# One-hot lookups of an embedding tower: high halves copied to PSUM in the first set, and three more tables by 256-column products for the last two tiles

**Trace summary.** The page is one execution under the profiler, slowest core; times in us unless marked ns, Lnnn a source line. Parts: engine busy times, 40 slices in busy tenths (PEclk is TensorE's granted clock), DMA queues, the critical chain, the costliest instruction groups (busy, mean ns, idle before and its releaser), DMA issues.

```text
span 386.5 us, 12629 instructions
## 1 busy us (share of the span) xinstructions
PE 338.9 (88%) x5551; PEld 270.7 (70%) x5551; DVE 207.6 (54%) x488; ACT 171.8 (44%) x346; POOL 280.6 (73%) x285
## 2 busy tenths in 40 slices
PE   1899998899998699999996899979997495988976
PEld 0677776678886488878884687858885374876765
DVE  1999985687474556396553556385442311232431
ACT  3688461556154524274243614256144513461531
POOL 6878787777777777777777777777777777777500
PEclk9999999999999899999999699999999577899999
DMA  7992466433332223342333233342222222222100
GB/s 139 237 237 54 129 213 220 112 77 97 85 81 61 73 78 81 80 109 79 76 78 82 56 78 81 80 106 52 49 56 55 53 56 56 51 54 58 49 3 3
DMA packets 18643, 33.59 MB, mean 87 GB/s; under 512 B 8111, under 2 KB 8751, under 8 KB 18589
## 3 DMA queue, kind: packets, MB, share of 16 engines
q0 software_dynamic: 8704, 17.84, 19.1%
q1 hardware_dynamic: 9454, 14.88, 14.0%
q10 hardware_dynamic: 432, 0.07, 0.1%
HBM read 32.77 MB, written 0.01 MB: 85 GB/s over the span
## 4 chain that ended last, share of the span: by engine, by line
PE 67%; POOL 15%; issue 7%; DMA 6%; ACT 4%; DVE 1%; SPq 0%; ACTq 0%; DVEq 0%
PE found L367 17%; PE found L369 16%; POOL gathered L344 15%; PE gram L402 10%; PE acc L444 8%; PE turned L388 6%; PE acc L454 6%; DMA gathered<-in_tbl,index_all 4%; PE acc L427 2%; ACT zpairs L627 2%; DMA table<-in_tbl 1%; ACT embed L595 1%; PE acc L376 1%; ACT dense_t L654 0%; DVE low L777 0%
## 5 line engine op out<-in xcount | busy, mean ns | idle before, releaser
L344 POOL DMA_INDIRECT gathered<-in_tbl,index_all x272 | 279.5, 1028 | 83.4 <-issue 81.1
L797 DVE TENSOR_SCALAR onehot<-ids_row,row_no 125x512 fp32r<-125x512 int32 (+1 forms) x290 | 130.8, 496 | 14.0 <-PE found L369 13.3
L367 PE MATMUL found<-onehot,high 125*128 125x512 f32 x290 | 126.7, 437 | 4.1 <-DVE onehot L797 4.0
L369 PE MATMUL found<-onehot,low 125*128 125x512 f32 x290 | 116.5, 402 | 0.0
L367 PEld LDWEIGHTS found<-onehot,high 125*128 125x128 f32 x290 | 56.1, 193 | 15.7 <-DVE low L777 4.7
L402 PEld LDWEIGHTS gram<-embed 128*32 128x32 f32 x4096 | 46.3, 112 | 24.6 <-issue 22.5
L388 PE MATMUL turned<-ident,gathered 128*128 128x128 f32 x272 | 44.3, 283 | 21.7 <-DMA gathered<-in_tbl,index_all 19.1
L369 PEld LDWEIGHTS found<-onehot,low 125*128 125x128 f32 x290 | 56.5, 195 | 9.0
L402 PE MATMUL gram<-embed 128*32 128x27 f32 x4096 | 54.7, 198 | 8.5 <-issue 3.7
L388 PEld LDWEIGHTS turned<-ident,gathered 128*128 128x128 f32 x272 | 33.0, 144 | 35.4 <-DMA gathered<-in_tbl,index_all 23.5
L819 DVE COPY_PREDICATED slots<-mask,gram 128x192 f32<-128x192 int32 x32 | 11.9, 373 | 82.6 <-ACT slots L621 79.2
(11 more groups left out here) (44 smaller groups left out, 185.5 us busy)
## 6 DMA issues: line engine op xcount, KB each, us to landing
ids_row<-in_one_hot_ids SPq DMA_DIRECT2D x27, 256.0 KB, 3.7
gathered<-in_tbl,index_all POOLq DMA_INDIRECT x272, 2.6
table<-in_tbl SPq DMA_DIRECT2D x8, 448.0 KB
w1p<-in_w_pairs SPq DMA_DIRECT2D x1, 768.0 KB
dense_t<-in_x_t SPq DMA_DIRECT2D x1, 768.0 KB, 8.4
table<-in_tbl SPq DMA_DIRECT2D x1, 560.0 KB
w<-in_w_top SPq DMA_DIRECT2D x1, 512.0 KB
table<-in_tbl SPq DMA_DIRECT2D x8, 52.0 KB
```

The costliest lines, as they stand in the source:

```text
L344: nc.gpsimd.indirect_dma_start(gathered[:, tile % 2, r, :], None, tables[GATHERED[r]], bass.IndirectOffsetOnAxis(ap=index_all[:, tile, r:r ...
L367: nc.tensor.matmul(found[q % 2][:], high[k][:, c, :], columns, start=(c == 0), stop=False)
L369: nc.tensor.matmul(found[q % 2][:], low[k][:, c, :], columns, start=False, stop=(c == CHUNKS[k] - 1)).then_inc(onehot_used, 1)
L797: nc.vector.tensor_scalar(onehot[:, step % RING, :], ids, row_no[0:OH_K, row:row + 1], None, ALU.is_equal).then_inc(onehot_ready, 1)
```

**Timings so far.**

| what | before |
|---|---|
| median of three runs | 386.92 us |
| profiled execution: own time / span | 388.3 / 386.5 us |
| busy PE / PEld | 338.9 (88%) / 270.7 (70%) us |
| busy DVE / ACT / POOL | 207.6 (54%) / 171.8 (44%) / 280.6 (73%) us |
| 272 gathers on POOL: busy, mean of one, idle before them | 279.5 us, 1028 ns, 83.4 us (81.1 of it issue) |
| a gather between 355 and 365 us, and the issue before it | 0.94 and 0.30 us |
| first and last gather begin at | 2.82 and 364.00 us |
| products of a chunk: high half, low half (512 columns) | 437 and 402 ns (mean) |
| subtraction of VectorE for a low half | 1.22 us for 8 chunks, nine in all, from 8.95 to 46.42 us |

**Reference program.**

```python
e = jnp.stack([tbl_f[ids[:, f]] for f in range(26)], axis=1)     # 26 lookups per sample
sd = jnp.einsum('bfd,bd->bf', e, dense)
ss = jnp.einsum('bfd,bgd->bfg', e, e)
pairs = ss[:, iu, ju]                                              # upper triangle, k=1
h = jnp.concatenate([dense, sd, pairs, dense], axis=1)
h = jnp.maximum(h @ W_top1 + b_top1, 0.0)                          # 607 -> 512
h = jnp.maximum(h @ W_top2 + b_top2, 0.0)                          # 512 -> 256
y = h @ W_top3                                                     # 256 -> 1
```

**Change tried.** In the first set ScalarE copies eight chunks of each high half also into the two PSUM banks of `gram`, and VectorE's subtraction reads them there, in two halves of four chunks; ScalarE no longer makes one one-hot for each of six tables, and VectorE makes them all. Tables 4, 8 and 9 (1250 rows each) are no longer gathered for tiles 14 and 15: they are loaded into the place of used halves, split, and looked up by 30 steps of 256 columns, 24 of them in the gaps of pair 6 and six in place of one `stay_busy`. Each of the two tiles then has four groups of gathers in place of five.

```diff
-ONE_HOT = (2, 12, 17, 18, 19, 20, 24, 25, 0)
...
+SETTLED = (2, 12, 17, 18, 19, 20, 24, 25, 0)
+LATE = (4, 8, 9)
+ONE_HOT = SETTLED + LATE
 CHUNKS = (8,) * 8 + (10,)
+LATE_CHUNKS = 10
...
-GATHERED = tuple(f for f in range(F) if f not in ONE_HOT)
-NO, NG = len(ONE_HOT), len(GATHERED)
+GATHERED = tuple(f for f in range(F) if f not in ONE_HOT) + LATE
+NO, NG, N_LATE = len(SETTLED), len(GATHERED), len(LATE)
...
+ALL_STEPS = STEPS * NB + LATE_CHUNKS * N_LATE
...
+LAST_GROUPS = (4, 4, 3, 3)
...
+LAST_TWO = NT - 2
...
+LATE_GAPS = {"turn_a0": 2, "turn_a1": 2, "turn_a2": 2, "turn_a3": 2, "turn_a4": 2, "gram_a0": 1, "gram_a1": 1,
+             "turn_b0": 2, "turn_b1": 2, "turn_b2": 2, "turn_b3": 2, "turn_b4": 2, "gram_b0": 1, "gram_b1": 1}
+LAST_STEPS = 6
...
-        high = [sb(f"high{k}", [OH_K, CHUNKS[k], D], F32R) for k in range(NO)]
-        low = [sb(f"low{k}", [OH_K, CHUNKS[k], D], F32R) for k in range(NO)]
...
+        high, low = [None] * (NO + N_LATE), [None] * (NO + N_LATE)
+        def halves(k, stack):
+            high[k] = sb(f"high{k}", [OH_K, CHUNKS[k], D], F32R, stack)
+            low[k] = sb(f"low{k}", [OH_K, CHUNKS[k], D], F32R, stack)
...
+        for k in range(N_EARLY, NO):
+            halves(k, ctx)
+        with ExitStack() as early:
+            for k in range(N_EARLY):
+                halves(k, early)
...
+        with ExitStack() as arrival:
+            late_table = [sb(f"late_table{e}", [OH_K, LATE_CHUNKS, D], F32, arrival) for e in range(N_LATE)]
+        for e in range(N_LATE):
+            low[NO + e] = sb(f"low{NO + e}", [OH_K, LATE_CHUNKS, D], F32R)
+        for e in range(N_LATE):
+            high[NO + e] = sb(f"high{NO + e}", [OH_K, LATE_CHUNKS, D], F32R)
...
+            def load_late(e):
+                sp.wait_ge(onehot_used, done_with(LATE_CHUNKS * (e + 1)))
+                load_table(sp, NO + e)
...
-            sp.wait_ge(onehot_used, STEPS)
             sp.dma_start(w2[:], w_top2.rearrange("(k p) h -> p k h", p=128)).then_inc(weights_loaded, 16)
...
-            for q in range(NO + N_IDS, NO * NB):
+            for q in range(NO + N_IDS, NO * NB + N_LATE):
                 load_ids(q)
+                e = q - (NO * (NB - 1) + N_IDS)
+                if 0 <= e < N_LATE:
+                    load_late(e)
...
-                for g in range(N_GROUPS):
-                    group = N_GROUPS * tile + g
+                for g in range(len(groups_of(tile))):
...
+                        if q < NO or q >= NO * NB:
                             pe.wait_ge(low_ready, k + 1)
...
+                    pe.wait_ge(onehot_ready, step + 1)
+                    wide = SET if q < NO * NB else PAIR
+                    nc.tensor.matmul(found[q % 2][:, 0:wide], high[k][:, c, :], onehot[:, step % RING, 0:wide],
                                      start=(c == 0), stop=False)
-                    nc.tensor.matmul(found[q % 2][:], low[k][:, c, :], columns,
-                                     start=False, stop=(c == CHUNKS[k] - 1)).then_inc(onehot_used, 1)
+                    nc.tensor.matmul(found[q % 2][:, 0:wide], low[k][:, c, :], onehot[:, step % RING, 0:wide],
+                                     start=False, stop=(c == chunks_of(k) - 1)).then_inc(onehot_used, 1)
...
-                        if v >= NP - 2:
+                        if v == NP - 2:
+                            look_up(ALL_STEPS - LAST_STEPS, ALL_STEPS)
+                        elif v > NP - 2:
                             stay_busy(5)
...
-                nc.scalar.copy(high[k][:], table[k][:, 0:CHUNKS[k], :]).then_inc(high_ready, 1)
+                if k >= NO:
+                    act.wait_ge(onehot_used, done_with(LATE_CHUNKS * (N_LATE + k - NO + 1)))
+                source = table[k][:, 0:CHUNKS[k], :] if k < NO else late_table[k - NO][:]
+                nc.scalar.copy(high[k][:], source).then_inc(high_ready, 1)
+            def copy_high(k):
+                if k > 0:
+                    act.wait_ge(low_ready, k)
+                act.wait_ge(high_ready, k + 1)
+                for i in range(2):
+                    ins = nc.scalar.copy(gram[i][0:OH_K, :].rearrange("p (c d) -> p c d", d=D),
+                                         high[k][:, 4 * i:4 * i + 4, :].bitcast(F32))
+                ins.then_inc(high_copied, 1)
...
                         act.wait_ge(onehot_used, table_end(q))
+                        if q >= NO * NB:
+                            act.wait_ge(fixed_placed, NT - 4)
+                            nc.scalar.copy(fixed[:, q - NO * NB, 2], found[q % 2][:, 0:PAIR]
+                                           ).then_inc(lookup_kept, 1)
+                            continue
...
+            def place_late(tile):
+                act.wait_ge(lookup_kept, NO * NB + N_LATE)
+                at = TILE * (tile % 2)
+                nc.scalar.copy(embed[tile % 2][:, :, NG - N_LATE:NG],
+                               fixed[:, 0:N_LATE, 2, at:at + TILE].rearrange("p f n -> p n f")
+                               ).then_inc(fixed_placed, 1)
...
             split_high(0)
+            copy_high(0)
             keep_ids(1)
             split_high(1)
+            copy_high(1)
             split_high(2)
...
             move_slots(v, 0)
             move_slots(v, 1)
+            keep_lookups(ALL_STEPS - LAST_STEPS, ALL_STEPS)
+            hidden(v, 0)
+            place_late(NT - 2)
+            hidden(v, 2)
             place_fixed(NT - 1)
-            hidden(v, 0)
-            hidden(v, 2)
+            place_late(NT - 1)
...
-                dve.wait_ge(high_ready, k + 1)
-                nc.vector.tensor_tensor(low[k][:], table[k][:, 0:CHUNKS[k], :], high[k][:].bitcast(F32),
-                                        ALU.subtract).then_inc(low_ready, 1)
+                if k >= NO:
+                    dve.wait_ge(high_ready, k + 1)
+                    nc.vector.tensor_tensor(low[k][:], late_table[k - NO][:], high[k][:].bitcast(F32), ALU.subtract
+                                            ).then_inc(low_ready, 1)
+                    return
+                dve.wait_ge(high_copied, k + 1)
+                if CHUNKS[k] > 8:
+                    nc.vector.tensor_tensor(low[k][:, 8:CHUNKS[k], :], table[k][:, 8:CHUNKS[k], :],
+                                            high[k][:, 8:CHUNKS[k], :].bitcast(F32), ALU.subtract)
+                for i in range(2):
+                    part = slice(4 * i, 4 * i + 4)
+                    ins = nc.vector.tensor_tensor(low[k][:, part, :], table[k][:, part, :],
+                                                  gram[i][0:OH_K, :].rearrange("p (c d) -> p c d", d=D),
+                                                  ALU.subtract)
+                ins.then_inc(low_ready, 1)
             def one_hots(first, end):
                 for step in range(first, end):
...
                 lay_over(a, 0)
+                if a == LAST_TWO - 4:
+                    split_low(NO)
...
```

More of the change, by code:

```diff
@@ L54, with groups_of, rows_of, group_number @@
 GROUPS = (4, 4, 3, 3, 3)
-GROUP_AT = tuple(sum(GROUPS[:g]) for g in range(len(GROUPS)))
-N_GROUPS = len(GROUPS)
+LAST_GROUPS = (4, 4, 3, 3)
+N_GROUPS, N_LAST_GROUPS = len(GROUPS), len(LAST_GROUPS)
+LAST_TWO = NT - 2
+def groups_of(tile):
+    return LAST_GROUPS if tile >= LAST_TWO else GROUPS
+def rows_of(tile, g):
+    at = sum(groups_of(tile)[:g])
+    return slice(at, at + groups_of(tile)[g])
+def group_number(tile, g):
+    if tile >= LAST_TWO:
+        return N_GROUPS * LAST_TWO + N_LAST_GROUPS * (tile - LAST_TWO) + g
+    return N_GROUPS * tile + g
+def rows_due(tile, g):
+    full = min(tile, LAST_TWO - 2 + tile % 2) // 2 + 1
+    late = 1 if tile >= LAST_TWO else 0
+    return GROUPS[g] * full + (LAST_GROUPS[g] if late else 0)
 GAPS = {"turn_a0": (1, 1), "turn_a1": (1, 1), "turn_a2": (1, 1), "turn_a3": (1, 1), "turn_a4": (4, 5),
@@ L64 @@
         "gram_b0": (2, 0), "layer_2": (2, 0), "gram_b1": (5, 0), "layer_3": (4, 0)}
+LATE_GAPS = {"turn_a0": 2, "turn_a1": 2, "turn_a2": 2, "turn_a3": 2, "turn_a4": 2, "gram_a0": 1, "gram_a1": 1,
+             "turn_b0": 2, "turn_b1": 2, "turn_b2": 2, "turn_b3": 2, "turn_b4": 2, "gram_b0": 1, "gram_b1": 1}
+LAST_STEPS = 6
 def steps_by(u, name):
+    names = list(GAPS)
     if u >= NP - 2:
-        return STEPS * NB
-    names = list(GAPS)
+        return STEPS * NB + sum(LATE_GAPS.get(n, 0) for n in names[:names.index(name) + 1])
     done = sum(GAPS[n][u % 2] for n in names[:names.index(name) + 1])
@@ L76, in gap @@
 def gap(u, name):
-    return GAPS[name][u % 2] if u < NP - 2 else 0
+    return GAPS[name][u % 2] if u < NP - 2 else LATE_GAPS.get(name, 0)
 def table_end(q):
+    if q >= NO * NB:
+        return STEPS * NB + LATE_CHUNKS * (q - NO * NB + 1)
     return STEPS * (q // NO) + FIRST[q % NO + 1]
-def made_by_act(end):
-    return sum(FIRST[k] + 7 < end for k in ACT_MAKES)
 def step_place(step):
+    if step >= STEPS * NB:
+        e, c = divmod(step - STEPS * NB, LATE_CHUNKS)
+        return NO + e, c, NO * NB + e
```

(86 more changed lines are left out.)

49 lines of the change are left out of this document (19 added, 30 removed).

**Outcome.** The kernel now needs 0.82% more time.

The changed kernel takes 390.23 us (median of four runs, 389.02 to 391.53), the kernel before in the same sessions 386.75 us. The ratio is 1.0082 with a 95% interval of 1.0046 to 1.0118: slower by 0.8%. The profiled execution took 389.09 us with a span of 387.1 us, 0.6 us more than the profiled execution of the kernel before, while the medians lie 3.5 us apart: the profiles show where time went in one execution of each.

The account below looks back on a forecast made before the run. Gathers were taken to bind up to tile 13's turn at 326 us, then TensorE with ScalarE's copies. From 387 us, 2 for tile 13 landing sooner and 1.3 in the tail came off: 383.7 us, range 378 to 389.

Parts of the forecast that it names:

- From there to the end it is TensorE with copies of ScalarE: After tile 13's turn at 326.02 us TensorE and ScalarE's copies bind; one group less saves about 1.3 us in tile 15.
- the sum: The forecast's addition for the whole kernel: 387 - 2 - 1.3 = 383.7 us.
- The six gathers lie behind the last place where gathers bind: Tiles 14 and 15: the gathers taken out, 7.5 us of GpSimd, come after tile 13, where gathers last bind.
- Tile 13 lands some 2 us sooner: Early gathers of 1.87 and 4.00 us shorten with the PSUM operand, so tile 13's gathers land some 2 us sooner.
- the reason: At the start, subtractions of two SBUF operands hold up gathers, 2 to 3 us of the excess; a PSUM operand may free them.
- About 2 us: First set: TensorE pays about 2 us for the later first subtraction and six one-hots returned to VectorE.
- 9 us: Pair 6: the 24 half-wide steps cost TensorE an estimated 9 us, mostly inside its waits for gathers.
- The four steps behind tile 13's last turn: Behind tile 13's last turn: four steps cost 1.6 us, which a fuller clock there should return.
- The strongest way to the other side: First set 4 us later, new steps dear as full ones (20 us), TensorE binds at tile 13: 393 us; over 1% slower 0.11.

**Why the prediction was wrong.**

I forecast 383.7 us, range 378 to 389; 390.23 us were measured, slower by 0.8%. The main cause is a wait that I had not looked for: TensorE ran out of instructions twice in the last two gram halves, for 2.05 and 2.15 us, and the second layer behind the first gap took 3.68 us in place of 2.05, most of it at a clock of 1.2 GHz. TensorE's instructions come in packets of 16 KB, a block of 256 instructions each, and both gaps stand where one block ends and the next has not come.

It is shown from both sides. With the changed kernel's stream moved by 136 instructions ahead of tile 15's last turns (37 tiny products without a use in place of three longer ones), all other work the same, both gaps are gone and it takes 383.05 us, 1.25% below the kernel before. With the stream moved by a whole block, 256 instructions, the gaps are back at the same products, and it takes 391.25 us. The kernel before, moved by 120 instructions so that its block ends fall into the last two gram halves near where the changed kernel has them, gets a gap in each and takes 392.94 us. What the low clock owes to the gaps is less sure: in the last of these runs it was at 1.2 GHz ahead of the first gap already.

- **"From there to the end it is TensorE with copies of ScalarE", with one group per tile less: this step failed.** The tail's own work did shrink: from tile 13's last turn to tile 15's first gram it is 40.4 us in place of 42.2, 1.8 us less where 1.3 was forecast. But the sum put TensorE's instruction supply at nothing, and from that gram to the end it is 24.5 us in place of 18.2. New and removed instructions move the places where the stream passes from one block to the next. In the kernel before, the blocks that end in this stretch were followed by blocks whose packets began 3.4 us or more ahead; now one packet began 0.14 us ahead of the last weight load of the block before it, and the weight loads went on 2.4 us after the packet began. The page before held the sign: four gaps of "issue" inside gram products, 3.7 us, the longest 1.3.
- **"The six gathers lie behind the last place where gathers bind": true of the profiled execution, by little.** In the kernel before, the last gather begins at 364.00 us, and at tile 15's last turn the profile puts the wait of the weight load down to a gather's landing and that of the product, 0.04 us later, to a copy; the two end at nearly the same time:

```profile
366.77 0.31 PEld L388 LDWEIGHTS turned<-ident,gathered 128*128 128x128 f32 x3 [0.60 <-DMA gathered<-in_tbl,index_all]
```

With tile 13 landing sooner, gathers bind in tile 15: the kernel before with 30 tiny products without a use had tile 13's last turn at 322.70 us in place of 326.02, and there tile 15's last turn waited 2.76 us for a landing. In the changed kernel the last gather begins at 354.77, and tile 15's turns wait for none. So the six gathers can be worth more than the 1.3 us that the sum gave them; how much is not shown.

- **"Tile 13 lands some 2 us sooner": not shown.** The profile has it 3.8 us sooner (322.19 against 326.02), but the same kernel before with 30 tiny products had it at 322.70: one execution differs from the next by as much. GpSimd does begin more gathers in the first 62 us, 41 or 42 in four executions of the changed kernel with and without tiny products, against 38 and 40 in two of the kernel before, which at 1.25 us each points the way that was forecast. Yet the copies to PSUM alone, with every tile's 17 gathers as before, measured 388.31 us, a ratio of 1.0000 (0.9961 to 1.0039). What holds of the reason: with VectorE making all one-hots, the changed kernel with the subtraction of two SBUF operands put back took 398.82 us, so there the PSUM operand is worth 8.6 us. Why it is worth nothing to the kernel before is not shown; one difference is that there ScalarE made one one-hot of each of six tables.
- **"About 2 us" for the later first set: too small. "9 us" for the 24 new steps: borne out.** The first gram came 3.3 us later (59.40 against 56.13 us). In mid-run at full clock a product of 256 columns follows the one before by 0.12 us, but the first of a step and those at the lower clock take 0.2 us and more; from each start to the next, the 48 products of the 24 steps come to 8.7 us. TensorE's waits for gathers fell by about as much as both together, from 19.1 to 7.6 us.
- **The four steps behind tile 13's last turn, paid back by a fuller clock: borne out in this profile.** From that turn to tile 14's first it is 9.5 us in place of 10.3, at a granted clock of 1.00 in place of 0.75.
- **The strongest way to the other side** was put on the first set and on dear products, 393 us. The time went to that side, but neither of the two brought it there.

That the changed kernel without the gaps takes 383.05 us, near the 383.7 forecast, is partly luck: the 2 us that the sum gave to an earlier tile 13 are not shown. Where the tables by products gain 5 us beyond the copies to PSUM alone (383.05 against 388.31 us) is open too; the gathers of tile 15 that no longer bind are a likely part.

The Trainium skill, page Runtime: NRT & Kernel Launch, section Instruction fetch mechanics, says that an engine's instructions come in blocks of 16 KiB, 256 instructions, by the sequencer's own DMA queue, and that crossing a block's end is mostly hidden. The trace agrees with the size (44 packets, 0.72 MB, gaps 256 apart), and with "mostly": of 32 block ends inside grams, seven stop TensorE by over 0.3 us in the changed kernel and three in the kernel before, and two of the seven cost 4.2 us at the worst place. Why those blocks were asked for so late is open. The place alone does not decide: a shift by 136 made earlier, in pair 6, took the two gaps away but got one of 2.09 us in tile 13's first gram (388.65 us), and most grams are crossed without one.

The Trainium skill, page SBUF — State Buffer, section SBUF: two separate sides, says that a two-port operation of VectorE locks GpSimd out from writing the descriptors of its DMAs. With the subtraction back in SBUF, a gather of 5.86 us that ended only when VectorE turned to a PSUM source agrees; yet the next one, of 3.34 us, ended in the midst of a run of one-hots, and in the changed kernel gathers beside a run of ten (49.8 to 53.8 us) took at most 1.36 us, so a run does not always hold one.

**What to carry to other kernels.**

When a change adds or removes instructions of an engine that runs hundreds of short ones in a row, count its stream: here gaps of "issue" at a fixed count apart, 256 instructions, were block ends, and a few harmless instructions placed in a wait ahead of them moved them to where the next block came in time. Test a disappointing change with such a shift before throwing it away; here it turned +0.8% into -1.25%. And check every place that the shift moves: the one made in pair 6 got a new gap in tile 13, the one made as late as tile 14's first layer did not.

**What the runs showed of the hardware.**

- In the traces of seven kernels TensorE stands idle for over 1 us inside a gram 25 times, each time at the same count of its instructions modulo 256. It goes on 2.2 to 2.7 us after the packet of 16 KB begins, also with idle DMA engines (0.00 to 0.06 of their time around 364 us).
- Moving the stream by exactly 256 instructions brings the gaps back to the same products (behind 122 and 101 of them); moving it by 136 takes them away, and moving the kernel before by 120 makes two.
- A gather on GpSimd that takes 0.94 us alone took up to 5.86 us while VectorE ran SBUF-to-SBUF operations without a break. With the subtraction from PSUM there are single ones too: 4.05 us from 54.62 us, beside one-hots, in the changed kernel with its late shift.
